# A fused cross-attention and feed-forward kernel on one core: head 0's probabilities turned by TensorE, and another order within the odd heads

## The edit

It has three parts.

1. Head 0. Its exponentials are written by batch and not by block of 32, TensorE turns each batch by a transpose into the banks of the scores, and VectorE copies these into pT. VectorE's two block turns and the 16 transfers of head 0 are gone. On TensorE the transposes stand between the two halves of head 1's queries, and the scores of head 1 wait for the copies.
2. Odd heads. The first half of the next head's queries, which stood between key product 1 and the attention of the head before, stands between key products 2 and 3.
3. ScalarE splits the query weights of head 2 before two splits of key weights, and not after them.

```diff
@@ -280,6 +280,7 @@
         p_done = sem("p_done")
         p_turned_done = sem("p_turned_done")
         turned = sem("turned")
+        first_turned = sem("first_turned")
         last_pT_done = sem("last_pT_done")
         attn_done = sem("attn_done")
         attn_hi_done = sem("attn_hi_done")
@@ -376,10 +377,6 @@
             load_q(2)
             sp.wait_ge(bias_done, 1)
             load_pos(2, 0)
-            sp.wait_ge(p_turned_done, 1)
-            move_blocks((0, 1))
-            sp.wait_ge(p_turned_done, 2)
-            move_blocks((2, 3))
             sp.wait_ge(q_lo_done, 3)
             load_q(3)
 
@@ -659,6 +656,9 @@
             def by_blocks(b):
                 return p_blocks[:, :, b, :]
 
+            def by_batches(b):
+                return last_pT[:, b, :].rearrange("p (k c) -> p k c", c=Q)
+
             def in_place(b):
                 return p[:, b, :].rearrange("p (k c) -> p k c", c=Q)
 
@@ -766,9 +766,9 @@
 
 
             for hf in range(2):
-                exps(0, hf, by_blocks)
+                exps(0, hf, by_batches)
             for hf in range(2):
-                normalise(0, hf, by_blocks)
+                normalise(0, hf, by_batches)
             act.wait_ge(lora_stored, 16 * C)
             copy_first_values(6)
             copy_first_values(7)
@@ -776,9 +776,9 @@
             drain_q(1, 0, next_queries[0])
             split_k(1, 1, key_slot(1, 1))
             drain_q(1, 1, next_queries[1])
+            split_q(2)
             for p_at in (2, 3):
                 split_k(1, p_at, key_slot(1, p_at))
-            split_q(2)
 
             def odd_head(g, j, last):
 
@@ -1080,8 +1080,13 @@
             scale_rows(0, 1)
             for b in range(HB + 1, B):
                 residual(b)
-            turn_blocks(0)
             split_first(7, ctx_lo[:, 4, :, :], ctx_sum[3], ctx_hi[:, 4, :, :])
+
+            for hf in range(2):
+                dve.wait_ge(first_turned, hf + 1)
+                dve.tensor_copy(pT[:, :, hf * HB:(hf + 1) * HB, :],
+                                s_ps[hf][:, :, :].rearrange("p b (i c) -> p i b c", c=Q)).then_inc(pT_loaded, 8 * NQ * NQ)
+            dve.sem_inc(p_turned_done, 2)
             split_q(2)
 
             def odd_head(g, j, last):
@@ -1314,10 +1319,16 @@
             scores(0, 1)
             for b in (6, 7):
                 first_values(b)
+            queries(1, 0, next_queries[0])
             for hf in range(2):
-                queries(1, hf, next_queries[hf])
+                pe.wait_ge(p_done, hf + 1)
+                for i, b in enumerate(halves(hf)):
+                    t = pe.transpose(s_ps[hf][:, i, :], last_pT[:, b, :], ident[:, :])
+                t.then_inc(first_turned, 1)
+            queries(1, 1, next_queries[1])
 
             pe.wait_ge(ctx_lo_done, SPLITS)
+            pe.wait_ge(pT_loaded, 16 * NQ * NQ)
 
             def odd_head(g, j, last):
 
@@ -1332,18 +1343,18 @@
                     pe.wait_ge(values_copied, 2 * COPIES * (g + 1))
                 key_product(m, 0, key_slot(j, 0))
                 key_product(m, 1, key_slot(j, 1))
-
                 if j == 1:
                     pe.wait_ge(values_added, 2 * ADDS * (g + 1))
-                else:
-                    pe.wait_ge(out_added, B * (2 * g + 1))
-                queries(h + 1, 0, query_bank(j, 0))
                 pe.wait_ge(pT_loaded, 16 * NQ * NQ * h)
                 for hf in range(2):
                     pe.wait_ge(biased, 2 * h + hf + 1)
                     attend(j - 1, hf, s_flat(hf), moved)
                 pe.wait_ge(keys_copied, COPIES * m + 1)
                 key_product(m, 2, key_slot(j, 2))
+
+                if j == 3:
+                    pe.wait_ge(out_added, B * (2 * g + 1))
+                queries(h + 1, 0, query_bank(j, 0))
                 pe.wait_ge(keys_copied, COPIES * m + 3)
                 key_product(m, 3, key_slot(j, 3))
                 key_product(m, 4, key_slot(j, 4))
```

## The program it belongs to

```python
def _L0_xattn_ref(hidden_states, key_value_states, attention_mask, position_bias, ln_weight, w_q, w_k, w_v, w_out):
    x = _rmsnorm(hidden_states, ln_weight)
    h_q = (x @ w_q.T).reshape(b, lq, H, DH)          # H = 32, DH = 128, D = 512
    h_k = (key_value_states @ w_k.T).reshape(b, lk, H, DH)
    h_v = (key_value_states @ w_v.T).reshape(b, lk, H, DH)
    score = jnp.einsum('bqhd,bkhd->bhqk', h_q, h_k) + position_bias[None]
    score = softmax(jnp.where(m, score, -inf))
    attn = jnp.einsum('bhqk,bkhd->bqhd', score, h_v).reshape(b, lq, H * DH)
    return hidden_states + attn @ w_out.T

x = x + _L0_xattn_ref(_layernorm(x), ctx_4096, mask, ...)
W = NF4_CODE[w_codes] * absmax
xn = _layernorm(x)
x = x + (xn @ W.T + 2.0 * (xn @ W_a @ W_b))
```

## Baseline

| | us |
|---|---|
| median of 3 runs | 851.13 (850.92 to 851.74) |
| profiled execution | 851.89, span 850.1 |
| TensorE matmul busy | 829.5 (98%) |
| GpSimd busy | 539.0 (63%) |
| VectorE busy | 455.3 (54%) |
| ScalarE busy | 447.9 (53%) |
| DMA engines, mean share | 24.5% for the data queue |

### Its profile

How to read it: one execution, slowest core, us unless ns; L and a number is a source line. 1 busy time by engine, 2 the same in 40 slices (tenths; PEclk the granted TensorE clock), 3 DMA queues, 4 the chain that set the end, 5 groups by cost and what they waited for, 6 DMA issues and landing times.

```text
span 850.1 us, 15758 instructions
## 1 busy us (share of the span) xinstructions
PE 829.5 (98%) x4694; PEld 719.7 (85%) x4694; DVE 455.3 (54%) x754; ACT 447.9 (53%) x1297; POOL 539.0 (63%) x556
## 2 busy tenths in 40 slices
PE   9998999999999999999999999999999999999998
PEld 6886888988889888988889888898889888898886
DVE  6774556255544647245562555435472465626683
ACT  5755464365635645354644656456463546447632
POOL 1575668657774768747686577846687476865430
PEclk9999999999999999999999999999999999999999
DMA  8213323122211222112231222112221232211102
GB/s 330 81 45 98 93 70 104 54 73 81 89 37 52 92 68 93 28 68 93 68 95 61 69 85 89 37 52 91 68 94 28 66 94 68 93 53 46 48 13 87
DMA packets 51125, 64.98 MB, mean 76 GB/s; under 512 B 11008, under 2 KB 37248, under 8 KB 50080
## 3 DMA queue, kind: packets, MB, share of 16 engines
q1 hardware_dynamic: 51104, 64.73, 24.5%
HBM read 44.24 MB, written 4.19 MB: 57 GB/s over the span
## 4 chain that ended last, share of the span: by engine, by line
PE 92%; ACT 3%; DVE 3%; SPq 1%; issue 1%; DMA 0%; POOL 0%; ACTq 0%; POOLq 0%
PE w_ps L1179 44%; PE o_ps L1179 33%; PE s_ps L1215 6%; PE s_ps L1221 6%; ACT kT L606 1%; ACT p_blocks L655 1%; SPq L341 1%; DVE stats L901 1%; DVE resid L1017 1%; PE s_ps L1179 1%; ACT p_blocks L606 0%; PE s_ps L1245 0%; PE o_ps L1245 0%; PE w_ps L1281 0%; PE w_ps L1236 0%
## 5 line engine op out<-in xcount | busy, mean ns | idle before, releaser
L534 POOL TENSOR_SCALAR picked<-codes 128x256 f32<-128x256 int32 x112 | 128.8, 1150 | 19.2 <-POOL level L537 15.6
L499 POOL TENSOR_TENSOR p<-pos_raw,mask_add 128x1024 f32<-128x1024 f32 x32 | 69.4, 2170 | 99.6 <-ACT p_blocks L655 99.3
L655 ACT ACTIVATE p_blocks<-p,neg_max 128x128 f32<-128x128 f32 x248 | 96.5, 394 | 50.7 <-DVE neg_max L994 46.4
L471 POOL TENSOR_TENSOR ring_lo<-k_raw,ring_hi 128x256 fp32r<-128x256 f32 x105 | 77.4, 750 | 52.6 <-ACT ring_hi L606 49.6
L537 POOL TENSOR_TENSOR level<-level,picked 128x256 f32<-128x256 f32 x112 | 87.4, 781 | 20.8 <-POOL picked L534 20.8
L1179 PE MATMUL w_ps<-ctx_hi,ring_hi 128*128 128x512 f32 x210 | 86.7, 413 | 14.0 <-ACT kT L606 14.0
L606 ACT ACTIVATE ring_hi<-k_raw 128x256 fp32r<-128x256 f32 x105 | 38.8, 412 | 103.6 <-POOL k_raw L461 103.6
L1017 DVE TENSOR_TENSOR resid<-o_ps,resid 128x512 f32<-128x512 f32 x102 | 68.7, 686 | 43.5 <-PE o_ps L1179 43.3
L1179 PE MATMUL w_ps<-ctx_hi,ring_lo 128*128 128x512 f32 x210 | 82.8, 394 | 0.0
L1179 PE MATMUL w_ps<-ctx_lo,ring_hi 128*128 128x512 f32 x210 | 82.3, 392 | 0.0
L606 ACT ACTIVATE p_blocks<-p_blocks,row_scale 128x128 f32<-128x128 f32 x248 | 77.7, 398 | 1.1 <-DVE row_scale L1001 1.1
(11 more groups left out here) (226 smaller groups left out, 2297.8 us busy)
## 6 DMA issues: line engine op xcount, KB each, us to landing
pT<-p_blocks SPq DMA_DIRECT2D x496, 32.0 KB, 1.8
k_raw<-k_dram SPq DMA_DIRECT2D x16, 512.0 KB, 3.3
wv_raw<-wv_dram SPq DMA_DIRECT2D x8, 1024.0 KB, 4.9
q_raw<-q_dram SPq DMA_DIRECT2D x32, 256.0 KB, 3.5
wo_raw<-wo_dram SPq DMA_DIRECT2D x32, 256.0 KB, 3.9
resid<-x_dram SPq DMA_DIRECT2D x2, 1024.0 KB, 12.0
pos_raw<-pos_dram SPq DMA_DIRECT2D x32, 64.0 KB, 4.0
out_dram<-resid SPq DMA_DIRECT2D x8, 256.0 KB, 2.0
```

The costliest lines, as they stand in the source:

```text
L471: return pool.tensor_tensor(out, whole, hi.bitcast(f32), ALU.subtract)
L499: pool.tensor_tensor(p[:, :, :], pos, mask_add[:, :, :], ALU.add).then_inc(bias_done, 1)
L534: then(pool.tensor_scalar((level if code == 0 else picked)[:, :], codes[:, :], float(code), NF4[code], match, ALU.mult))
L655: e = act.activation(out(b), p[:, b, :].rearrange("p (k c) -> p k c", c=Q), ACT.Exp, bias=neg_max[:, b:b + 1], accum_out=prob_sum[:, b:b + 1])
```

## On the chip

Run time went down by 2.3%.

The changed kernel takes 831.98 us (831.02 to 832.45, 4 runs) where the kernel before takes 851.2 us: a ratio of 0.977, 95% interval 0.9755 to 0.9789. The forecast was 831.1 us, range 828.3 to 835.5.

What follows compares the result with a forecast made beforehand. The prediction took TensorE to bound the kernel. Fourteen odd heads at 1.05 us (14.7) plus head 1 (5.3) gave 20.0 us off 851.2, so 831.1 us, range 828.3 to 835.5.

Steps and rivals of the forecast that it cites:

- The wait was one for latency, not for a late engine: Odd heads, key products 2 to 3: ScalarE idled 1.48 us until the product ended, copied in 0.60; TensorE's gap was 0.76.
- 1.05 us for each pause, from starts and not from the drawn idle: Odd heads 3 to 29: 0.93 us lost between starts plus 0.12 for the restarted matmul, 14 x 1.05 = 14.7 us.
- Head 1: Head 1: fourth key product starts near 73.7 instead of 77.42 us, 3.7 us, plus 1.6 of the clock: 5.3 us.
- the cost of the transposes: TensorE ahead of head 1's scores: the transposes were to cost 1 to 1.7 us.
- the moved query split: Head 1: the earlier query split frees VectorE for head 1's bias; no size of its own.
- the sum: Whole kernel: 14.7 us from fourteen odd heads plus 5.3 us from head 1, 20.0 us in all.
- The way to a slower time: Loop without pauses: lower clock granted for long, 150 matmuls at 0.43 instead of 0.23 cost 30 us, 861 us; slower 0.02.
- the loop: Odd heads 3 to 29: queries placed between the third and fourth key products save 14.7 us.

## Afterwards

### Why the prediction was right

The main cause of the 19.2 us is that the twelve matmuls of the next queries now cover ScalarE's copy of kT between two key products (2 and 3) that use one PSUM bank. Of the two traces' difference of 20.2 us, 14.0 lie between head 2's scores and the last head's, where this was the only pause of TensorE. The new order put alone into the kernel before brought 14.1 us (837.35 us), and with the order alone taken back the changed kernel took 846.49 us, 14.5 more. The rest is head 1: with head 0's probabilities turned by TensorE and the query split moved, but the old order, the kernel won 4.9 us, one pause of head 1 itself still in it. The two shares, 14.1 and 4.9, add up to 19.0.

**The wait was one for latency, not for a late engine: right.** The prediction read this from ScalarE's own idle time: 1.48 us waiting for the product's end, a copy of 0.60, and then TensorE's restart. With only three of the twelve matmuls left between the two products the kernel took 836.94 us, 5.0 more than with all twelve: the distance from one product's last start to the next one's first stayed 1.15 us, and what did not fit under it was lost. Had ScalarE needed the head start that the earlier attention gives, nearly the whole pause would have come back (846.7 us). The Trainium skill (Perfetto Trace Analysis, Optimizing Tensor Performance, Matmuls) says that matmul groups should rotate through PSUM banks so that one group's copying out overlaps the next group's matmuls, with one accumulation in one bank. This case's traces agree: the key products 2 and 3 share a bank, and what helped was a group for another bank between them.

**1.05 us for each pause, from starts and not from the drawn idle: nearly right in its size.** The prediction added the lost 0.93 us between starts and 0.12 for the slower restart, and took this for each of the 14 odd heads from 3 to 29, for 14.7 us; the drawn idle of 0.76 would have given 10.6. From its scores to the next head's, an odd head got 1.02 us shorter on average, 14.3 us in all (head 7: from 19.63 us to 18.59). Head 30, told below, took 0.26 of this back, which leaves the 14.0. The kernel with three matmuls in between shows the rule of counting starts more sharply, as it draws no idle time there at all and loses 0.34 us a head. The Trainium skill (Perfetto Trace Analysis, Tensor Engine Instruction (MATMUL, LD_WEIGHTS)) says that the profiler computes a matmul's end from its size, so that its drawn time is a model; the trace agrees, with matmuls drawn 0.39 us long that start 0.23 apart.

**Head 1: right in its mechanism, too small in its size.** Here the exponentials had waited for head 0's transfers, TensorE then for ScalarE, and the clock had sagged. The forecast had 5.3 us, 3.7 from an earlier key product 3 and 1.6 of the clock. Measured were 5.85 (6.11, less 0.26 that lie ahead of the change): 4.24 from product 3, which was put at 73.7 us and started at 72.92, and 1.61 behind it, where the clock is now 1.00 (8.30 us to head 2's scores instead of 9.91). The step that missed was the cost of the transposes, put at 1 to 1.7 us: the eight took 0.80 (58.69 to 59.49), and from the last query matmul ahead of them to head 1's scores it took 3.88 us instead of 2.95, 0.93 more. The second half of the queries stands behind the transposes, and ScalarE's copy of it, the query split, VectorE's bias and the exponentials follow one another from there; the exponentials were put at 66.5 us and began at 65.81. Of the 4.2 us, about 1.2 are due to the moved query split, which the forecast named but did not price by itself: with the split alone put back the kernel took 833.42 us, in a single run.

**What the sum left out: transfers that land just in time.** With TensorE faster, the scores of heads 2 and 30 are ready while the transfers of the head before are still landing. In head 2 this cost TensorE nothing. In head 30 the exponentials waited for the row maxima before, and wait for a transfer now:

```profile
785.11 0.41 ACT L655 ACTIVATE p_blocks<-p,neg_max 128x128 f32<-128x128 f32 x1 [1.74 <-DVE neg_max L994]
...
764.99 0.40 ACT L652 ACTIVATE p_blocks<-p,neg_max 128x128 f32<-128x128 f32 x1 [2.02 <-DMA pT<-p_blocks]
```

The second line is of the changed kernel. Its exponentials start 2.61 us after the last kT copy does, where it was 2.34, and TensorE's wait for the last queries grew from 0.44 to 0.69. With the new order alone in the kernel before the same gate cost more, 1.0 us in head 2 and 0.85 in head 30.

**The way to a slower time did not come.** The forecast's way to 861 us was a lower clock for long in a loop without pauses. TensorE has no pause now between 100 and 300 us, and the granted clock there is 1.00. The forecast of 831.1 and the measured 831.98 are closer than the terms, by luck: head 1 gave 0.5 more than forecast and the loop 0.7 less.

### What to carry to other kernels

Where a copy stands between two products on one PSUM bank, look at the copying engine's own idle time. If it waited for the product's end, freeing that engine earlier brings nothing, and independent matmuls that fill the distance from start to start bring nearly all of it: here the distance is 1.15 us, so four or more matmuls at 0.23 would do, by an estimate from these rows that no run tested (three did not, twelve did). From there on the copying engine's own chain of work sets what is left to win: with twelve, ScalarE's copy in head 7 was done 0.85 us before it was needed. Count such pauses from start to start: a gap in which nothing is drawn idle can still lose a third of a microsecond in each round. And once the bottleneck engine stops less, look at what lands just in time behind it, here the transfers of the probabilities.

### What the runs showed of the hardware that was not expected

- A pause of 3.2 or 3.3 us was followed by a stretch in which matmuls start 0.43 us apart (the granted clock at 1.2 GHz), and pauses of 0.76 us were not. What the sag costs hangs on where it falls. In the kernel before it came behind the last wait of head 1 and cost 1.6 us. With the order alone changed TensorE lost as much to it (1.7 us, a mean of 0.83 over 10 us against 0.94 and 0.89), but ahead of a product that would otherwise have had to await ScalarE's copy, and by an estimate from the rows only some 0.5 us of it delayed that product.
- Eight fp32 transposes of 128x128 took 0.80 us on TensorE, 0.10 each, and the 8 products of a head's scores, which the trace shows as 16 matmuls, took 1.70 (206.60 to 208.30 us before). They replaced 16 transfers. In the later heads the issue alone of such 16 takes 10 us (0.59 to 0.63 each), and head 1's exponentials had waited 4.37 us until those of head 0 had landed, 2.3 us of it after the row maxima were ready (67.99 to 70.30).
- A transfer from p_blocks to pT mostly lands 1.8 us after its issue, but up to 2.9 us in the kernel before, 3.6 in the changed one and 3.3 with the order alone changed. Where the exponentials wait for all 16, the last landing counts. In the changed kernel they went on 1.9 us after the last issue, in heads 2 and 30, and with the order alone changed 3.3 and 3.0 us after it.
